# Scoring and combining node rows in two halves at the end of a graph and expert kernel

**Trace summary.** How to read it: one execution, slowest core, us unless ns; L and a number is a source line. 1 busy time by engine, 2 the same in 40 slices (tenths; PEclk the granted TensorE clock), 3 DMA queues, 4 the chain that set the end, 5 groups by cost and what they waited for, 6 DMA issues and landing times.

```text
span 1352.7 us, 21523 instructions
## 1 busy us (share of the span) xinstructions
PE 1039.6 (77%) x4513; PEld 704.8 (52%) x4513; DVE 810.5 (60%) x2604; ACT 792.8 (59%) x1934; POOL 758.3 (56%) x811
## 2 busy tenths in 40 slices
PE   1486898658988898677766674899999999996308
PEld 0254565427677676343433342856666566665307
DVE  6999989497877777787787776401020312104455
ACT  4478999925776676699998892333332433323014
POOL 2140000356777777777777772077777777777420
PEclk9897888858777877789899987599999999998559
DMA  4020000224565554333333337012112121113912
GB/s 136 8 93 3 0 0 0 93 78 160 173 195 174 172 191 157 105 104 105 105 105 105 105 102 162 11 25 73 41 41 50 46 57 40 40 41 94 402 43 95
DMA packets 73334, 126.13 MB, mean 93 GB/s; under 512 B 20700, under 2 KB 51234, under 8 KB 73298
## 3 DMA queue, kind: packets, MB, share of 16 engines
q0 software_dynamic: 31728, 64.95, 18.1%
q1 hardware_dynamic: 38428, 57.60, 12.5%
q10 hardware_dynamic: 3142, 3.20, 0.7%
HBM read 102.19 MB, written 23.49 MB: 93 GB/s over the span
## 4 chain that ended last, share of the span: by engine, by line
PE 46%; DVE 18%; DMA 18%; issue 7%; ACT 5%; POOL 4%; DVEq 1%; ACTq 1%; SPq 0%; POOLq 0%
DMA big_m<-h_rows,region 17%; PE bank L1075 13%; PE bank L1084 13%; PE bank L1010 10%; POOL big_m L554 2%; PE bank L1139 2%; PE bank L1039 2%; DVE big_w L1177 2%; POOL big_m L580 2%; PE bank L951 1%; PE bank L973 1%; ACT big_m L696 1%; ACT big_g L723 1%; DVE big_g L1421 1%; PE bank L899 1%
## 5 line engine op out<-in xcount | busy, mean ns | idle before, releaser
L554 POOL DMA_INDIRECT big_m<-h_rows,region x440 | 422.0, 959 | 295.6 <-issue 210.3
L1010 PE MATMUL bank<-big_m 128*128 128x256 f32 x880 | 328.4, 496 | 126.1 <-DMA big_m<-h_rows,region 91.9
L568 POOL DMA_INDIRECT big_g<-gat_rows,src_sorted x281 | 278.7, 992 | 144.3 <-issue 85.3
L1010 PEld LDWEIGHTS bank<-big_m 128*128 128x128 f32 x880 | 185.0, 239 | 243.6 <-issue 102.2
L1372 DVE TENSOR_TENSOR xs<-xs,bank 128x256 f32 x440 | 183.4, 417 | 122.8 <-PE bank L1010 98.0
L1084 PE MATMUL bank<-big_w,big_h 128*128 128x256 f32 x800 | 185.2, 379 | 0.6 <-ACT big_y L795 0.6
L1075 PE MATMUL bank<-big_t,big_w 128*128 (+1 forms) x448 | 177.2, 551 | 0.7 <-DVEq L1528 0.7
L1084 PEld LDWEIGHTS bank<-big_w,big_h 128*128 128x128 f32 x800 | 145.6, 190 | 34.4 <-issue 9.6
L1075 PEld LDWEIGHTS bank<-big_t,big_w 128*128 128x128 f32 x448 | 79.7, 192 | 87.4 <-issue 83.6
L786 ACT ACTIVATE big_h<-bank,b_sb 128x512 f32<-128x512 f32 (+1 forms) x112 | 71.1, 641 | 89.0 <-PE bank L1075 87.8
L795 ACT ACTIVATE big_y<-bank 128x256 f32<-128x256 f32 x100 | 38.3, 383 | 141.5 <-PE bank L1086 141.5
(11 more groups left out here) (374 smaller groups left out, 1529.3 us busy)
## 6 DMA issues: line engine op xcount, KB each, us to landing
big_t<-gat_key_rows SPq DMA_DIRECT2D x24, 768.0 KB, 4.7
expert_rows<-big_y SPq DMA_DIRECT2D x24, 512.0 KB, 2.9
big_m<-h_rows,region POOLq DMA_INDIRECT x440
big_g<-gat_rows,src_sorted POOLq DMA_INDIRECT x281, 2.4
big_w<-in_L_ffn_W SPq DMA_DIRECT2D x8, 512.0 KB, 7.4
big_g<-expert_rows SPq DMA_DIRECT2D x7, 512.0 KB, 15.7
h_rows<-big_y SPq DMA_DIRECT2D x25, 128.0 KB, 1.7
xs<-in_x ACTq DMA_DIRECT2D x1, 3072.0 KB
```

Source lines behind the costliest of these rows:

```text
L554: pool.indirect_dma_start(rows[:, k % slots, :], None, table, bass.IndirectOffsetOnAxis(ap=numbers[:, k:k + 1], axis=0)).then_inc(landed[k ...
L568: pool.indirect_dma_start(GT[:, k, :], None, gat_dram, bass.IndirectOffsetOnAxis(ap=src_sorted[:, k:k + 1], axis=0)).then_inc(gat_in[sum(k ...
L1010: nc.tensor.matmul(agg_bank(u), S1[:, u, :], msgs[:, u, :], start=True, stop=True).then_inc(S["slots_free"], 1)
```

**Old kernel.**

| what | value |
|---|---|
| time, median of 3 runs | 1355.33 us (1353.17 to 1356.04) |
| profiled execution: its own time, its span | 1354.53 us, 1352.7 us |
| node row gathers issued (GpSimd) | 1264.85 to 1295.87 us, one each 1.25 us |
| scoring (VectorE), 1297.3 to 1316.8 us | VectorE busy 16.53 of 19.5 us, granted clock 0.50 |
| first result of TensorE copied out, second | starts at 1322.89, 1325.82 us |
| further results of TensorE | one each 2.16 us |
| ScalarE, load of a function table | 1.28 us |
| DMA, 1280 to 1283 and 1286 to 1297 us | 399 and 97 GB/s |

**Task.**

```python
agg = segment_sum(h[src] * alpha, dst) + b_gat              # [nodes, HEADS * NUM_EXPERTS], 4 * 4
scores = _layernorm(agg, ln_gamma, ln_beta).reshape(M, HEADS, NUM_EXPERTS).mean(1)
topk_s, topk_i = jax.lax.top_k(scores, TOP_K)               # TOP_K = 2
w = jax.nn.softmax(topk_s, axis=-1)
for ei in range(NUM_EXPERTS):
    g = jnp.where(topk_i == ei, w, 0.0).sum(-1)
    hh = jax.nn.gelu(x @ W1[ei] + b1[ei], approximate=False)
    out = out + g[..., None] * (hh @ W2[ei] + b2[ei])
x = x + out
```

**Modification.** The 25 tiles are divided in tiles 0 to 12 and tiles 13 to 24. Gathers of each half signal a semaphore of their own, and the whole scoring runs once for each half, over 13 and 12 tiles. ScalarE and TensorE combine the tiles of the first half, VectorE those of the second, after it has scored both. ScalarE's Exp, Sqrt and Exp of the second half are placed among its diagonals and copies. Two operations that scaled a sum by 1/16 are folded in their neighbours.

```diff
-    PE_TILES = [t for t in range(1, NT, 2)]
+    NODE_PARTS = (range(0, 13), range(13, NT))
+    PE_TILES = [t for t in NODE_PARTS[0]]
     DVE_TILES = [t for t in range(NT) if t not in PE_TILES]
...
-        sums_in = sem("sums_in")
+        sums_in = [sem(f"sums_in{n}") for n in range(len(NODE_PARTS))]
...
             for t in range(NT):
                 pool.indirect_dma_start(node_sums[:, t, :], None, sums_dram,
-                                        bass.IndirectOffsetOnAxis(ap=endpos[:, t:t + 1], axis=0)).then_inc(sums_in, 16)
+                                        bass.IndirectOffsetOnAxis(ap=endpos[:, t:t + 1], axis=0)).then_inc(sums_in[int(t in NODE_PARTS[1])], 16)
...
-            exponentials(len(ENDS) + 2, node_exp[:, :, 0:2 * HEADS])
-
-            act.wait_ge(S["var_c"], 1)
-            nc.scalar.activation(pair[:, 1, :], pair[:, 0, :], ACT.Sqrt).then_inc(S["std_c"], 1)
-            act.wait_ge(S["wexp_in"], 1)
-            nc.scalar.activation(gate[:, :, :], gate[:, :, :], ACT.Exp).then_inc(S["wexp_out"], 1)
-
-            for s in range(2):
-                act.wait_ge(y_stored[s], 16 * (EX // 2) * (NBLK + 1))
-            act.wait_ge(S["gate_ready"], 1)
+            def part_of(n):
+                return slice(NODE_PARTS[n][0], NODE_PARTS[n][-1] + 1)
+
+            def joined_exp(n):
+                exponentials(len(ENDS) + 2 + n, node_exp[:, part_of(n), 0:2 * HEADS])
+
+            def score_root(n):
+                act.wait_ge(S["var_c"], n + 1)
+                nc.scalar.activation(pair[:, 1, part_of(n)], pair[:, 0, part_of(n)], ACT.Sqrt).then_inc(S["std_c"], 1)
+
+            def gate_exp(n):
+                act.wait_ge(S["wexp_in"], n + 1)
+                nc.scalar.activation(gate[:, :, part_of(n)], gate[:, :, part_of(n)], ACT.Exp).then_inc(S["wexp_out"], 1)
...
-            for n in range(len(PE_TILES) + 1):
+            joined_exp(0)
+            score_root(0)
+            gate_exp(0)
+            for s in range(2):
+                act.wait_ge(y_stored[s], 16 * (EX // 2) * (NBLK + 1))
+            act.wait_ge(S["gate_ready"], 1)
+            gate_diagonals(0)
+            gate_diagonals(1)
+            joined_exp(1)
+            for n in range(2, len(PE_TILES) + 1):
                 if n < len(PE_TILES):
                     gate_diagonals(n)
-                if n:
-                    combined_leaves(n - 1)
+                combined_leaves(n - 2)
+                if n == 3:
+                    score_root(1)
+                if n == 5:
+                    gate_exp(1)
+            combined_leaves(len(PE_TILES) - 1)
...
+            def scores(n):
+                tiles = NODE_PARTS[n]
+                w, part_of = len(tiles), slice(tiles[0], tiles[-1] + 1)
...
+                dve.wait_ge(sums_in[n], 16 * w)
...
-            steps.done(V.tensor_scalar(pair[:, 4, :], pair[:, 4, :], 1.0 / CH, None, ALU.mult))
-            steps.done(V.tensor_tensor(agg[:, :, :], agg[:, :, :], node(pair[:, 4, :]), ALU.subtract))
+                steps.done(V.scalar_tensor_tensor(row_of, node(small[:, 4, :]), -1.0 / CH, row_of, ALU.mult, ALU.add))
...
-            steps.done(V.tensor_scalar(pair[:, 5, :], pair[:, 5, :], 1.0 / CH, None, ALU.mult))
-            inverse_deviation(pair, pair[:, 5, :], "c")
+                inverse_deviation(small, small[:, 5, :], "c", n + 1, over=CH)
...
+            for n in range(len(NODE_PARTS)):
+                scores(n)
```

More of the change, by code:

```diff
@@ L1646, in _ @@
-            steps.done(V.tensor_tensor(agg2[:, :, :], agg[:, :, :], agg[:, :, :], ALU.mult))
-            steps.done(V.tensor_reduce(pair[:, 5, :], agg2[:, :, :], AX, ALU.add))
-            steps.done(V.tensor_scalar(pair[:, 5, :], pair[:, 5, :], 1.0 / CH, None, ALU.mult))
-            inverse_deviation(pair, pair[:, 5, :], "c")
-            steps.done(V.tensor_tensor(agg[:, :, :], agg[:, :, :], node(pair[:, 3, :]), ALU.mult))
-            steps.done(V.tensor_tensor(agg[:, :, :], agg[:, :, :], row(0), ALU.mult))
@@ L1652, in _ @@
[L1652 to L1677, removed]
+            def scores(n):
+                tiles = NODE_PARTS[n]
+                w, part_of = len(tiles), slice(tiles[0], tiles[-1] + 1)
+                own, other, weight = node_sums[:, part_of, :], node_carry[:, part_of, :], node_exp[:, part_of, :]
+                row_of, square, small = agg[:, part_of, :], agg2[:, part_of, :], pair[:, :, part_of]
+                score, rank, gates = sc4[:, :, part_of], rank4[:, :, part_of], gate[:, :, part_of]
+                def row(i):
+                    return gam_b[:, i, :].unsqueeze(1).to_broadcast([P, w, CH])
+                def node(v):
+                    return v.unsqueeze(2).to_broadcast([P, w, CH])
+                def by_head(v):
+                    return v.rearrange("p t (h e) -> p t h e", e=EX)
+                def over_experts(v):
+                    return v.unsqueeze(1).to_broadcast([P, EX, w])
+                dve.wait_ge(sums_in[n], 16 * w)
+                own_m, top_m = own[:, :, CH + HEADS:ROW], weight[:, :, 2 * HEADS:3 * HEADS]
+                steps.done(V.tensor_tensor(top_m, own_m, other[:, :, 0:HEADS], ALU.max))
+                steps.mark(V.tensor_tensor(weight[:, :, 0:HEADS], own_m, top_m, ALU.subtract))
+                steps.done(V.tensor_tensor(weight[:, :, HEADS:2 * HEADS], other[:, :, 0:HEADS], top_m, ALU.subtract))
+                dve.nop().then_inc(S["exp_in"], 1)
+                dve.wait_ge(S["exp_out"], len(ENDS) + 2 + n)
+                for v, first, scale in ((own, 0, weight[:, :, 0:HEADS]), (other, HEADS, weight[:, :, HEADS:2 * HEADS])):
+                    rows = by_head(v[:, :, first:first + CH])
+                    steps.mark(V.tensor_tensor(rows, rows, scale.unsqueeze(3).to_broadcast([P, w, HEADS, EX]), ALU.mult))
+                    steps.mark(V.tensor_tensor(v[:, :, first + CH:first + NS], v[:, :, first + CH:first + NS], scale, ALU.mult))
+                steps.wait()
+                steps.done(V.tensor_tensor(own[:, :, 0:NS], own[:, :, 0:NS], other[:, :, HEADS:HEADS + NS], ALU.add))
+                den = own[:, :, CH:NS]
+                steps.done(V.tensor_scalar(den, den, 1e-16, None, ALU.add))
+                steps.done(V.reciprocal(den, den))
+                steps.done(V.tensor_tensor(by_head(row_of), by_head(own[:, :, 0:CH]), den.unsqueeze(3).to_broadcast([P, w, HEADS, EX]), ALU.mult))
+                steps.done(V.tensor_tensor(row_of, row_of, row(2), ALU.add))
+                steps.done(V.tensor_reduce(small[:, 4, :], row_of, AX, ALU.add))
+                steps.done(V.scalar_tensor_tensor(row_of, node(small[:, 4, :]), -1.0 / CH, row_of, ALU.mult, ALU.add))
+                steps.done(V.tensor_tensor(square, row_of, row_of, ALU.mult))
+                steps.done(V.tensor_reduce(small[:, 5, :], square, AX, ALU.add))
+                inverse_deviation(small, small[:, 5, :], "c", n + 1, over=CH)
+                steps.done(V.tensor_tensor(row_of, row_of, node(small[:, 3, :]), ALU.mult))
+                steps.done(V.tensor_tensor(row_of, row_of, row(0), ALU.mult))
+                steps.done(V.tensor_tensor(row_of, row_of, row(1), ALU.add))
+                steps.done(V.tensor_reduce(score.rearrange("p e t -> p t e"), row_of.rearrange("p t (h e) -> p t e h", e=EX), AX, ALU.add))
+                steps.mark(V.memset(rank, 0.0))
+                steps.done(V.tensor_scalar(score, score, 1.0 / HEADS, None, ALU.mult))
+                for a in range(EX):
+                    for b in range(a + 1, EX):
+                        steps.done(V.tensor_tensor(small[:, 0, :], score[:, a, :], score[:, b, :], ALU.is_ge))
+                        steps.mark(V.tensor_tensor(rank[:, b, :], rank[:, b, :], small[:, 0, :], ALU.add))
+                        steps.mark(V.scalar_tensor_tensor(rank[:, a, :], rank[:, a, :], 1.0, small[:, 0, :], ALU.add, ALU.subtract))
+                        steps.wait()
+                steps.mark(V.tensor_scalar(rank, rank, 2.0, None, ALU.is_lt))
+                steps.done(V.tensor_reduce(small[:, 1, :], score.rearrange("p e t -> p t e"), AX, ALU.max))
+                steps.done(V.tensor_tensor(gates, score, over_experts(small[:, 1, :]), ALU.subtract))
+                dve.nop().then_inc(S["wexp_in"], 1)
+                dve.wait_ge(S["wexp_out"], n + 1)
+                steps.done(V.tensor_tensor(gates, gates, rank, ALU.mult))
+                steps.done(V.tensor_reduce(small[:, 2, :], gates.rearrange("p e t -> p t e"), AX, ALU.add))
+                steps.done(V.reciprocal(small[:, 3, :], small[:, 2, :]))
+                steps.done(V.tensor_tensor(gates, gates, over_experts(small[:, 3, :]), ALU.mult))
+                dve.nop().then_inc(S["gate_ready"], 1)
```

**Forecast.** One chain bounds the end: gathers, scoring, combining. Second half scored at 1320.4 us, VectorE's twelve tiles 19.0 to 1339.4, last store 4.9: span ends at 1344.3, 8.4 earlier; predicted 1347.0 us, 1342.0 to 1351.0 eight times in ten.

**Effect.** About level: a run takes 0.49% less time than it did.

| | before | after |
|---|---|---|
| time, median of 5 runs | 1355.10 us (1353.17 to 1356.04) | 1348.08 us (1347.48 to 1349.80) |
| profiled execution: its own time, its span | 1354.53, 1352.7 us | 1347.48, 1345.5 us |
| ratio after to before | | 0.9951, 95% interval 0.9937 to 0.9966 |
| first gather of a node row | 1264.85 us | 1266.67 us |
| first operation of the scoring | 1297.37 us | 1287.21 us |

A forecast was written before the change was run, and what follows sets the result against it.

The forecast's parts named there:

- Main cause: Combining by TensorE and ScalarE: begins 16 us earlier, ends near 1335.5 us instead of 1347.78, so VectorE ends last.
- The early start: Start of scoring: 13 tiles need only 13 gathers, so the first half starts at about 1286.2 us, 11.2 us earlier.
- Cost of half-wide operations: Scoring on VectorE: half the width saves about 0.2 us per wide operation; a half takes about 14.7 us, not 9.7.
- Landing of the 13th gather: Gathers before scoring: the 13th, issued by 1280.90 us, lands after the median 5.3 us, at about 1286.2.
- Waits on ScalarE: Second half's scoring: Exp behind eight diagonals stalls 1.9 us, Sqrt behind TensorE's second result and a table load 3.0.
- The end: After combining: VectorE ends last at 1339.4 us, then 4.9 us for the last store, span ending at 1344.3.
- Small operations: Scoring on VectorE: the two small operations removed save 0.4 us more.

**Why the prediction was right in its size, and which steps missed.**

The prediction of 1347.0 us was 1.1 us under the measured 1348.08. That it came so near is in part luck: two steps missed in opposite directions. Counted from the first gather, VectorE finished 2.8 us sooner than forecast in one execution (0.8 us by the start of scoring, 2.0 by the second half) and 1.4 us sooner in another, and the stores behind it took 2.1 us longer than forecast.

**Main cause, right.** Before, ScalarE and TensorE could combine their twelve tiles only after all scores were there: they worked from 1316.8 to 1347.8 us, while VectorE was done at 1337.95. The end waited 9.8 us for them alone (8.3 us in another execution). In the kernel after they start at 1301.85, while VectorE scores the second half, and are done with thirteen tiles at 1335.21, 3.2 us before VectorE. Four tiles were finished and a fifth was being copied when VectorE began to combine at 1319.36; the others ran beside its own twelve (19.1 us). So what had ended last no longer does. Counted from the first gather, the end came 7.6 us sooner (86.4 and 78.8 us, and 87.9 and 80.2, each pair at the same granted clock of TensorE).

**The early start only pays for cutting the scoring in two, as forecast.** The forecast was that scoring would start 11.2 us earlier and yet end 3.6 us later. Counted from the first gather it started 12.0 us earlier, lasted 32.15 us instead of 19.44 and ended 0.7 us later; in another execution it ended 2.1 us later. Halves with the tiles divided as before, all of them combined after both halves were scored, gave 1353.90 us against 1355.76, a gain of 1.9 us; the whole change with the scoring held back until all gathers had landed took 1361.21 us against 1355.76, 5.4 us more than before. Neither the early start nor the overlap carries the gain without the other.

**Cost of half-wide operations, right.** The forecast was 14.7 us for a half, and 14.6 were measured. Halves undisturbed by other work of ScalarE took 28.6 us together, against 18.7 for the same operations in one piece. A multiplication over 400 elements took 0.57 us and one over 208 took 0.37. The Trainium skill, page "VectorE: DVE Perf Modes", the section on the TRN2 errata, gives (N + 151)/0.96 ns for an fp32 tensor_tensor addition of N elements. An estimate by it is 574 ns and 374 ns, and the trace agrees.

**Landing of the 13th gather, a term counted double.** The forecast put the start of scoring 11.2 us earlier, by adding 5.3 us of landing time to the end of the instruction (0.95 us long). The landing time counts from its start: issued at 1281.85, landed 5.3 us later, at about 1287.1. The gain there was 12.0 us, 0.8 more than forecast. It was not 15 us, though twelve gathers fewer at 1.25 us each are waited for: the 13th took 5.3 us to land, the 25th in the kernel before only 2.3. In the kernel before, the DMA queues moved 391 GB/s from 1280 to 1286 us and 97 from 1286 to 1297; that this traffic is what delays the landing was not tested.

**Waits on ScalarE, right in mechanism and about right in size.** The forecast was that the second half would wait for its Exp behind eight diagonals and for its Sqrt behind TensorE's second result and a table load, 4.9 us on top of a half of 14.6. The second half took 17.5 us in one execution and 19.0 in another, against 14.0 when ScalarE had no other work, so the waits cost 3.5 to 5.0 us. The half itself was over-sized by 0.6 us. How long VectorE waits for the Sqrt hangs on TensorE's first two tiles, and so on the granted clock there: 2.2 us with 0.73 from 1302 to 1310 us, 3.6 with 0.60. By the Trainium skill, page "ScalarE: Activation LUTs", section "What ACT_TABLE_LOAD costs", a table load takes about 1283 ns and a drain of about 1380 ns more. The load in the trace is 1.28 us, as stated, but nothing of a drain is seen around it: the copy ahead of it ends at 1309.72, the load starts at 1309.74 and the Sqrt at 1311.03. The measurement decides.

**The end, the step that was wrong.** The prediction said that VectorE ends last, and that 4.9 us for the last store follow its last operation. VectorE does finish last, at 1338.45, but 7.05 us followed. SyncE stores tiles by number, and with TensorE's tiles numbered 0 to 12 and VectorE's 13 to 24 every finished tile of VectorE waited for tile 12, ready at 1335.21. Thirteen stores then went out back to back in 6.07 us. The last of them started at 1341.0, 2.5 us after VectorE was done. So the last work that set the end was TensorE's thirteenth tile with twelve more stores behind its own, not VectorE. With nothing but the order of the stores changed to that in which tiles are ready, 4.5 us followed VectorE's last operation, and the time was 1346.37 us (four runs, 1342.89 to 1347.75).

**What it did not see.** The strongest rival was never named: that before, the tiles were simply divided badly. Combining cost VectorE 1.58 us a tile and TensorE with ScalarE 2.16, and yet they had thirteen and twelve. Sixteen and nine tiles, with scoring in one piece and nothing else changed, took 1349.88 us against 1354.47, a gain of 4.6 us by the medians and 3.8 by the ratio (0.9972, 0.9961 to 0.9984). It ended 82.3 us after the first gather, the changed kernel 78.8, both with the same start of TensorE (7.5 us from the first diagonal to the second result copied). The 3.5 us between them are four tiles less for VectorE (6.3 us), less 0.7 us for the later end of scoring and 2.1 for the stores. So a large part of the gain could be had with no overlap; the change gets rid of the same idle time in another way, and of some more.

**Small operations.** The kernel before, with nothing changed but the two scalings by 1/16 folded into their neighbours and two operations on the ranks no longer waited for one by one, had 0.75 us less of scoring, and its time did not differ from before by more than the noise (ratio 0.9998, 0.9986 to 1.0010).

**Left open.** A combination of halves, ordered stores and another division was not tried.

**What to carry to other kernels.**

When two chains share the last stage, compare where each ends before restructuring: 9.8 us of idle time in one of them is a question of division first, and moving three of TensorE's tiles to VectorE got 4.6 us, where the whole change got 7.0. When a chain of small dependent operations is cut in two to start earlier, price the cut by the fixed part of each operation; here it ate 9.9 of the 12.0 us of the early start, waits on ScalarE ate the rest, and the gain came from what could run beside the second half. When the order in which results are ready changes, change the order of the stores with it: a queue that waits by number holds ready tiles back.

**What the runs showed of the hardware that was not expected.**

- One and the same program reached the first gather of node rows at 1264.8 and at 1266.4 us, and took 87.9 and 86.4 us from there on. Over nine profiles, five of them of other kernels with the same work up to there, the spread ahead of the first gather goes with how many matmuls are recorded from 110 to 250 us: 825 with a first gather at 1264.8, 811 at 1265.1, 804 at 1266.0, 800 at 1266.4, 795 to 799 at 1266.7 to 1268.1, 787 at 1269.5. The granted clock was 0.88 in the earliest and 0.84 in the latest, but 0.87 in two at 1267.5 and 1268.1 and 0.86 in one at 1266.0. So it goes with the clock at the ends of the range and only loosely between. The earliest, then the latest:

```profile
110.00:250.00 140.00, 124.62 (x825) 80.97 (x823) 122.60 (x120) 130.31 (x332) 0.00 (x0) 0.88 0.00 0
```

```profile
110.00:250.00 140.00, 125.97 (x787) 80.60 (x785) 123.18 (x121) 127.01 (x327) 0.00 (x0) 0.84 0.00 0
```

  A difference of 2 us between two single profiles says nothing of a change at the end of the kernel; the stages have to be compared, and more than once.
- A store of 128 KB cost SyncE 0.47 us when the next was ready: thirteen stores, the last of them of 53 rows only, took 6.07 us.
- TensorE's first two tiles took 7.5 or about 9 us from ScalarE's first diagonal to its second copied result, at a granted clock of 0.71 or 0.59, in the same kernel from one execution to the next. The kernel before and the kernel after each show both; three of the other kernels lie between, with 8.1 to 8.7 us.
